# A graph-attention block: when two weight matrices are fetched and prepared, which engine rounds the values' high halves, and who makes one more mask tile

### Which function is being tuned?

```python
def gat(x, adj, W_seq, a1, a2, W_out, b_out):
    seq = (x @ W_seq).reshape(N, H, DH)
    score1, score2 = einsum('nhd,d->hn', seq, a1), einsum('nhd,d->hn', seq, a2)
    scores = leaky_relu(score1[:, :, None] + score2[:, None, :], 0.2) + (1 - adj) * -65500.0
    hidden = einsum('hij,jhd->ihd', softmax(scores), seq).reshape(N, D)
    return elu(hidden @ W_out + b_out)

def quantised(x, adj, sf, weight, wgt_alpha, act_alpha, act_alpha2):
    wq = quantise((weight - mean(weight)) / std(weight), wgt_alpha, 3)   # signed, 7 levels
    support = relu((quantise(x, act_alpha, 4) @ wq))                     # 15 levels
    return (adj / sf) @ quantise(support, act_alpha2, 4) * sf

x = x + gat(relu(layernorm(x)), ...)
x = x + quantised(relu(layernorm(x)), ...)
```

### What does the change do?

SyncE issues the load of the layer-2 weight after the row load of head 7, not of head 4. The steps that prepare W_out and the weight move to later heads, one step of GpSimd to an earlier one. VectorE, not ScalarE, rounds the values' high halves: in head h behind its own masks of the fourth group and ahead of banks 4 and 5 of the head before. In odd heads ScalarE makes 12 mask tiles in place of 11, the twelfth from the fourth group.

```diff
-    ACT_OF = [[3, 3, 3, 2], [3, 3, 3, 2]]
+    ACT_OF = [[3, 3, 3, 2], [3, 3, 3, 3]]
...
                 row_load(h)
-                if h == 4:
+                if h == 7:
                     sp.wait_ge(wo_ready, 1)
                     sp.dma_start(wstage3, w_l1.rearrange("(c p) n -> p c n", p=P)).then_inc(w1_in, 16)
...
-                if h == 2:
+                if h == 1:
                     pool.wait_ge(wo_part_ready, 1)
...
-                if h == 7:
+                if h == 9:
                     pool.wait_ge(w1_sum_ready, 1)
...
-                if h == 9:
+                if h == 11:
                     pool.wait_ge(w1_ss_ready, 1)
...
-            def value_high(h):
-
-                act.wait_ge(scaled, h + 1)
-                act.activation(values[:, h % 2, :, 0], vtmp[:, h % 2], ACT.Copy).then_inc(high_ready, 1)
-
...
-            value_high(0)
             for h in range(H):
...
-                    if h and g == UG - 1:
-                        value_high(h)
                     for key in act_tiles(h, g):
                         act.activation(masks[:, h % SLOTS, key, :], s1row[:, h % SLOTS, :], ACT.Sigmoid,
                                        bias=sharps[:, key, h:h + 1], scale=SHARP, saturate=False).then_inc(act_masks, 1)
-                if h == 3:
+                if h == 4:
                     wout_high()
-                if h == 6:
+                if h == 8:
                     weight_sum()
-                if h == 8:
+                if h == 10:
                     weight_squares()
...
+            def value_high(h):
+
+                dve.wait_ge(scaled, h + 1)
+                dve.tensor_copy(values[:, h % 2, :, 0], vtmp[:, h % 2]).then_inc(high_ready, 1)
+
             value_products(0)
+            value_high(0)
             for h in range(H):
...
                     own_masks(h, g)
+                    if h and g == UG - 1:
+                        value_high(h)
                     if h and g >= 2:
                         for b in (4 * g - 8, 4 * g - 7):
                             evacuate(h - 1, b)
...
-                if h == 2:
+                if h == 3:
                     wout_scales()
-                if h == 4:
+                if h == 5:
                     wout_low()
-                if h == 11:
+                if h == 13:
                     quantise_weights()
```

### What does the profiler show before the change?

How to read it: one execution, slowest core, us unless ns; L and a number is a source line. 1 busy time by engine, 2 the same in 40 slices (tenths; PEclk the granted TensorE clock), 3 DMA queues, 4 the chain that set the end, 5 groups by cost and what they waited for, 6 DMA issues and landing times.

```text
span 690.0 us, 21676 instructions
## 1 busy us (share of the span) xinstructions
PE 576.5 (84%) x9669; PEld 482.2 (70%) x9669; DVE 555.4 (80%) x674; ACT 499.1 (72%) x384; POOL 163.0 (24%) x195
## 2 busy tenths in 40 slices
PE   0179995495989894799989999979999979899998
PEld 0145662495989894799989999979999835444443
DVE  2699995589999945999998999999999359997222
ACT  3378983999999509999999898699881067886100
POOL 2355650501111200111112502202201145552000
PEclk9999998697999998799999999999999989999999
DMA  6357872111010040101110110110104200000222
GB/s 229 137 184 247 299 267 77 51 64 62 3 64 3 4 175 12 63 9 58 64 65 3 64 64 3 64 65 3 64 3 160 89 1 2 1 0 2 91 77 76
DMA packets 14528, 51.18 MB, mean 74 GB/s; under 512 B 2272, under 2 KB 2528, under 8 KB 10336
## 3 DMA queue, kind: packets, MB, share of 16 engines
q1 hardware_dynamic: 14432, 49.72, 20.1%
HBM read 45.39 MB, written 4.33 MB: 72 GB/s over the span
## 4 chain that ended last, share of the span: by engine, by line
DVE 45%; PE 27%; issue 12%; ACT 10%; DMA 3%; POOL 2%; SPq 0%; DVEq 0%; POOLq 0%; ACTq 0%
DVE region L735 12%; DVE region L743 11%; PE bank L949 8%; PE bank L966 8%; ACT region L512 7%; DVE sums L752 5%; PE bank L953 4%; PE bank L921 3%; DMA s1row<-s_rows 2%; DVE sums L765 2%; DVE vtmp L779 2%; DVE vparts L856 1%; DVE region L824 1%; DVE lnst L826 1%; DVE region L836 1%
## 5 line engine op out<-in xcount | busy, mean ns | idle before, releaser
L949 PE MATMUL bank<-vparts,region 128*128 128x132 f16 x4096 | 374.4, 223 | 60.7 <-POOL vparts L400 23.8
L949 PEld LDWEIGHTS bank<-vparts,region 128*128 128x128 fp8e4 x4096 | 370.1, 98 | 63.0 <-issue 63.0
L953 PE MATMUL bank<-vparts,adjT 128*128 128x66 f16 x4096 | 373.8, 194 | 0.0
L953 PEld LDWEIGHTS bank<-vparts,adjT 128*128 128x128 fp8e4 x4096 | 367.8, 99 | 0.2 <-issue 0.2
L512 ACT ACTIVATE region<-s1row,sharps 128x2048 fp8e4<-128x2048 f32 x176 | 335.0, 1987 | 27.3 <-DMA s1row<-s_rows 27.3
L743 DVE TENSOR_TENSOR region<-region,adjT 128x2048 uint32<-128x2048 uint32 x64 | 146.5, 2289 | 18.9 <-ACT region L512 18.0
L735 DVE TENSOR_SCALAR region<-s1row,negs 128x2048 uint8<-128x2048 f32 x80 | 125.8, 1588 | 12.0 <-DMA s1row<-s_rows 12.0
L400 POOL TENSOR_TENSOR vparts<-vtmp,vparts 128x1056 f16<-128x1056 f32 x16 | 54.7, 3417 | 297.9 <-ACT vparts L482 291.0
L752 DVE TENSOR_REDUCE sums<-bank 128x132 f32<-128x264 f32 x128 | 49.0, 419 | 17.1 <-PE bank L953 17.1
L966 PE MATMUL bank<-region,adjT 128*128 128x512 f16 x256 | 56.1, 379 | 0.0
L1017 PE MATMUL bank<-wout,region 128*128 128x512 f16 x192 | 47.3, 399 | 0.0
(11 more groups left out here) (129 smaller groups left out, 566.8 us busy)
## 6 DMA issues: line engine op xcount, KB each, us to landing
region<-in_adj SPq DMA_DIRECT2D x16, 1024.0 KB, 5.4
s1row<-s_rows SPq DMA_DIRECT2D x16, 1024.0 KB, 4.7
region<-in_x SPq DMA_DIRECT2D x16, 256.0 KB, 3.1
region<-in_x SPq DMA_DIRECT2D x4, 1024.0 KB, 9.2
out_x<-s1row SPq DMA_DIRECT2D x16, 256.0 KB, 2.0
region<-in_L_gnn_W_seq SPq DMA_DIRECT2D x1, 1024.0 KB, 6.4
vparts<-in_L_gnn_W_out SPq DMA_DIRECT2D x1, 1024.0 KB, 7.7
vparts<-in_L_gnn_weight SPq DMA_DIRECT2D x1, 1024.0 KB, 6.8
```

What stands on the lines that cost most here:

```text
L949: pe.matmul(bank[b][:, q * HC:(q + 1) * HC], masks[:, j % SLOTS, key, tile], vparts[:, j % 2, key, :], start=key == 0 and q == 0, stop=Fal ...
L953: ins = pe.matmul(bank[b][:, q * HC + 2 * C:(q + 1) * HC], adjT8[:, key, tile], vparts[:, j % 2, key, 2 * C:HC], start=False, stop=key == ...
```

### How fast was the old version?

| | |
|---|---|
| time, median of 3 runs (lowest, highest) | 688.04 us (687.07, 690.37) |
| profiled execution: its time, its span | 691.78 us, 690.0 us |
| busy share of the span: PE, DVE, ACT, POOL | 84%, 80%, 72%, 24% |
| 250 to 280 us: busy PE, DVE, ACT of 30.00 | 16.32, 13.95, 21.08 us |
| 370 to 400 us: busy PE, DVE, ACT of 30.00; matmuls | 29.37, 26.97, 26.95 us; 666 matmuls at clock 1.00 |
| 430 to 460 us: busy PE, DVE, ACT of 30.00 | 25.36, 29.69, 24.30 us |
| chain that ended last, by engine | DVE 45%, PE 27%, issue 12%, ACT 10%, DMA 3% |

### Faster or slower?

The edit cost 5.8% of the run time.

The changed kernel took 728.81 us (728.21 to 730.45, 4 runs) against 689.03 us for the kernel before on the same chip: 5.8% slower, ratio 1.0583, 95% interval 1.0549 to 1.0618. The forecast of 696 us had the direction, but its range of 682 to 712 us missed by 17 us.

What follows compares the result with a forecast made beforehand. A ring through VectorE, GpSimd and TensorE bounds the head loop: fifteen turns of about 26.4 us make 396 us against 388 before, hole included, some 8 us more. Forecast 696 us, 682 to 712 in 8 of 10 cases.

Steps and rivals of the forecast that it cites:

- The hole at the row load: In the head loop, head 5's row load waits for W_out, costing TensorE 14.4 us; the later layer-2 weight load closes it.
- the ring: Head loop: bank 0 full, VectorE, GpSimd, TensorE's next head, bank 0 full; about 26.4 us a turn, fifteen turns 396 us.
- VectorE's and GpSimd's members of the ring: Per turn: bank 0 through own masks 6.0 us (even heads) or about 4.8 (odd), rounding 0.75; GpSimd 2.1, at worst 4.2.
- TensorE's term: TensorE's part of each turn: three groups and one bank at 22.6 us a head, 17.7 us.
- handovers: Passing work between engines in each turn, put at about 0.4 us.
- The forecast's way to a gain: TensorE's part and handovers come out shorter, 25.3 us a turn, and the closed hole wins: 680 us; faster by over 0.5%: 0.22.

### Why was the prediction right in direction and wrong in size?

**The main cause: the late rounding closed a ring through three engines.** GpSimd makes the values' low half by subtracting the rounded high half, and TensorE's next head waits for it. With the rounding on VectorE behind the emptying of TensorE's banks, that head could start only after TensorE had filled the first banks of the head before. TensorE waited 55.5 us for GpSimd between 180 and 590 us. With the same rounding on the same engine moved ahead of the emptying, the other changes left in, the kernel took 678.59 us in place of 728.81. This step of the forecast held.

**The hole at the row load was closed, as forecast.** In the kernel before, one row load was held back behind the wait for the prepared W_out, and TensorE lost 14.4 us there. Loading the layer-2 weight behind head 7's row, with the preparation steps moved alone, gave 680.12 us against 686.94. It is a real gain, and the ring took it back several times over: 41.4 us more from the first emptying of a bank to the last, with the gain already in it.

**VectorE's and GpSimd's members of the ring were sized well.** From the emptying of bank 0 to the end of the rounding the forecast had 5.55 us in odd heads and 6.75 in even ones, where VectorE makes one mask more; the trace has 5.8 and 7.0, where 0.3 us is a wait for the second bank that the forecast left out. The rounding took 0.71 us for an estimated 0.75, GpSimd 2.12 us for 2.1.

**The step that failed is TensorE's term.** The forecast gave TensorE 17.7 us from the first matmul of a head until its bank 0 is full (three of four groups and one bank, at 22.6 us a head). That pace was taken from a stretch at full clock without a long wait, and a lower clock behind the new waits was put at nothing. In the changed kernel the same work took 20.6 us (421.83 to 442.45) and 19.5 us (450.72 to 470.17) in two consecutive turns. Waits of 4.6 and 3.4 us for GpSimd stood ahead of them, and behind those the granted clock was 0.50 for some us: 0.85 and 0.92 on the mean. The 15 turns came out at 28.6 us on the mean, not 26.4; 2.2 us too little in each are the 33 us between forecast and time. Taking off VectorE's 6.4, GpSimd's 2.1 and 0.4 us of handovers leaves about 19.6 us for TensorE, so 1.9 of the 2.2 us are its term, and 0.3 the wait for the second bank. With 50 throwaway matmuls in each wait two turns that kept the full clock took 26.65 us on the mean, which is the 26.4 of the sum and about that 0.3, and the kernel took 715.82 us although it did more work. The Trainium skill, "TensorE: Matmul & The Clock Gate", section "HAM oscillation — how this bites in real kernels", describes a loop in which each wait for a DMA makes the next stretch of matmuls start throttled, so that the cost of the transition is paid in every round. The trace agrees, here with a wait for GpSimd: 28 matmuls in 2 us (452 to 454) where there are 49 at full clock.

The kernel before showed the price once, behind its 14.4 us wait (us of window; TensorE's busy us and matmuls; granted clock, DMA share, GB/s):

```profile
280.00:282.00 2.00, 1.28 (x16) 0.50 0.00 0
282.00:284.00 2.00, 2.00 (x30) 0.55 0.03 8
284.00:286.00 2.00, 2.00 (x50) 1.00 0.00 0
```

**The range was too narrow for the same reason.** The one member of the ring with a dearer price in the forecast was GpSimd, 4.2 us at worst, and it took 2.1; no case held a slower TensorE. The forecast's way to a gain, turns of 25.3 us and 680 us, needed turns shorter than the 26.04 and 27.25 us that they took at full clock.

**What stays open.** The moved loads and preparation alone gained 6.8 us and not the 13 read from the spacing of the emptyings. That run's profiled execution (679.53 us) had 11.1 us less from the first emptying to the last than the profiled one of the kernel before; but that one, 691.78 us, lay 3.7 us above the median of its runs, so part of the 11.1 is that. The rest isn't settled. Nor is it settled how short a wait leaves the clock alone: with the rounding moved ahead, TensorE paused three times for about 3 us, and the clock fell to 0.50 behind the pauses of 3.01 and 3.32 us and stayed at 1.00 behind one of 3.03 us.

### What carries over to other kernels?

Before moving a step to another engine, follow in program order what now stands ahead of it and what waits for its product: a step of 0.7 us cost 50 us because it was put behind a wait for the engine that it feeds. An engine with idle time is a poor home for a step whose place in its queue lies behind such a wait, and a busy one can be a good home at an earlier place. When a change gives TensorE a wait of several us in every round, price its next stretch partly at the lower clock, from a row of the same kernel that shows that, and not at the rate of an undisturbed stretch.

### What did the runs show of the hardware that was not expected?

- **Extra matmuls made the kernel faster.** 800 matmuls without use, run while TensorE waited, took the ratio to the kernel before from 1.0583 to 1.0408, because the clock stayed at full in most turns: in 9 of the 14 between GpSimd's starts at 160.66 and 546.20 us its mean was 1.00.
- **GpSimd's subtraction has a price set by its neighbour, and the neighbour may pay instead.** Begun beside VectorE's emptying of banks it took 2.12 us, and VectorE's AND, begun 0.5 us later, took 3.76 us in place of 2.28: it ended 2.2 us after GpSimd did. Begun 0.17 us behind the start of a VectorE mask of 1.28 us it took 3.09 us, its 2.1 us and about what was left of the mask; begun 0.06 us behind the start of an AND of 2.29 us, in the kernel before, it took 4.2 us. The Trainium skill, "SBUF — State Buffer", section "Summary: rules for kernel authors", says that of a GpSimd instruction that reads SBUF and certain VectorE instructions, among them those with two inputs in SBUF, the second to start is blocked until the first is done. These durations agree with that.
- **TensorE pauses about 3 us at every fourth head.** Where no longer wait covers it, the trace shows a pause at the start of each later pass of TensorE's loop, which covers four heads: 2.9 to 3.6 us in the kernel before, 3.0 to 3.3 with the rounding moved ahead, 2.9 to 3.0 with the throwaway matmuls. The profile books most of them on VectorE's emptying of banks, though with the throwaway matmuls, in the turn at 461.75 us, bank 0 had long been empty. The cause wasn't tested.
